# Six of ten node tiles normalised from a transposed copy of x, with their statistics broadcast through DRAM

**Profile.** The page is one execution under the profiler, slowest core; times in us unless marked ns, Lnnn a source line. Parts: engine busy times, 40 slices in busy tenths (PEclk is TensorE's granted clock), DMA queues, the critical chain, the costliest instruction groups (busy, mean ns, idle before and its releaser), DMA issues.

```text
span 486.4 us, 9576 instructions
## 1 busy us (share of the span) xinstructions
PE 458.8 (94%) x2748; PEld 389.7 (80%) x2748; DVE 398.0 (82%) x967; ACT 326.3 (67%) x783; POOL 179.1 (37%) x173
## 2 busy tenths in 40 slices
PE   3999999999899799999999999989999999999993
PEld 2788788789776477778887888878999999999983
DVE  5858645476888788896887888789999999999986
ACT  5286465613357868877888885368877887778761
POOL 3319300800400000000000000006899999999993
PEclk9999999999999999999999999999999999999997
DMA  8976332200023422332222211211011111100005
GB/s 309 355 252 216 94 104 64 86 1 2 7 89 100 132 58 79 96 98 67 67 67 73 89 51 34 77 34 55 2 32 34 32 34 33 34 11 3 0 10 203
DMA packets 34026, 38.75 MB, mean 80 GB/s; under 512 B 2350, under 2 KB 23246, under 8 KB 33968
## 3 DMA queue, kind: packets, MB, share of 16 engines
q1 hardware_dynamic: 33696, 37.69, 24.7%
q10 hardware_dynamic: 272, 0.36, 0.2%
HBM read 31.16 MB, written 6.89 MB: 78 GB/s over the span
## 4 chain that ended last, share of the span: by engine, by line
PE 70%; DVE 15%; issue 5%; ACT 5%; DVEq 2%; DMA 1%; SPq 1%
PE ps L1332 25%; PE ps L1624 20%; PE ps L1640 10%; PE ps L1428 5%; PE ps L1552 4%; DVE key_hot L1088 2%; DMA x_sb<-in_x 1%; PE ps L1348 1%; DVE lo_hot L1084 1%; PE ps L1322 1%; PE ps L1484 1%; DVE stats L899 1%; PE ps L1419 1%; DVE xn L912 1%; DVE x_sb L1216 1%
## 5 line engine op out<-in xcount | busy, mean ns | idle before, releaser
L568 POOL TENSOR_TENSOR up_s<-gate_s,up_s 128x512 f32<-128x512 f32 (+2 forms) x33 | 36.1, 1095 | 198.9 <-DVE up_s L1260 198.9
L1624 PE MATMUL ps<-xnT_h,t_w 128*128 128x384 f32 (+2 forms) x264 | 94.1, 357 | 1.2 <-DVE gate_s L1260 0.9
L1624 PE MATMUL ps<-xnT_l,t_w 128*128 128x384 f32 (+2 forms) x264 | 92.8, 352 | 0.0
L577 POOL TENSOR_TENSOR accT<-down_s,accT 128x512 f32<-128x512 f32 (+2 forms) x62 | 68.1, 1100 | 9.9 <-ACT down_s L819 8.8
L1084 DVE TENSOR_TENSOR lo_hot<-iota,edge 125x256 f16<-125x256 f16 x122 | 51.3, 421 | 22.8 <-PE ps L1428 14.0
L1332 PE MATMUL ps<-w_h,xnT_h 128*128 128x512 f32 (+1 forms) x160 | 66.3, 414 | 2.8 <-ACT ps L755 2.2
L1260 DVE SCALAR_TENSOR_TENSOR gate_s<-ps,sc,gate_s 128x512 f32<-128x512 f32 (+2 forms) x99 | 63.7, 644 | 1.1 <-ACT gate_s L819 0.5
L1332 PE MATMUL ps<-w_l,xnT_h 128*128 128x512 f32 (+1 forms) x160 | 63.7, 398 | 0.0
L1260 DVE SCALAR_TENSOR_TENSOR up_s<-ps,sc,up_s 128x512 f32<-128x512 f32 (+2 forms) x99 | 63.6, 642 | 0.0
L1332 PE MATMUL ps<-w_h,xnT_l 128*128 128x512 f32 (+1 forms) x160 | 63.3, 396 | 0.0
L1088 DVE TENSOR_SCALAR key_hot<-iota,edge 125x320 f16<-125x320 f16 x244 | 62.2, 297 | 0.1
(11 more groups left out here) (165 smaller groups left out, 1022.0 us busy)
## 6 DMA issues: line engine op xcount, KB each, us to landing
piece<-in_L_ffn_w_gate SPq DMA_DIRECT2D x11, 256.0 KB, 3.9
piece<-in_L_ffn_w_up SPq DMA_DIRECT2D x11, 256.0 KB, 3.7
piece<-in_L_ffn_w_down SPq DMA_DIRECT2D x11, 256.0 KB, 3.8
raw_f<-in_L_ffn_w_gate SPq DMA_DIRECT2D x11, 256.0 KB, 2.8
raw_f<-in_L_ffn_w_up SPq DMA_DIRECT2D x11, 256.0 KB, 2.9
ternary_gate_up<-t_out SPq DMA_DIRECT2D x22, 128.0 KB, 2.9
raw_f<-in_L_ffn_w_down SPq DMA_DIRECT2D x11, 256.0 KB, 3.1
tb_w<-ternary_gate_up SPq DMA_DIRECT2D x11, 256.0 KB, 2.8
```

What stands on the lines that cost most here:

```text
L568: pool.tensor_tensor(up_s[:, full_of(t) % 3, 0:w], gate_s[:, full_of(t) % 2, 0:w], up_s[:, full_of(t) % 3, 0:w], ALU.mult).then_inc(hid_re ...
L577: pool.tensor_tensor(acc_rows(t, slot), down_s[:, (add_turn(t, slot) - 1) % 3, 0:c1 - c0], acc_rows(t, slot), ALU.add).then_inc(added, 1)
L1624: last = pe.matmul(group_rows(t, slot), t_w[:, j % 3, part, n, :], xnT[q][:, n, c0:c1], start=(q == 0), stop=(q == 1))
```

**Starting point.**

| what | value |
|---|---|
| profiled execution, own time | 488.25 us |
| its span in the trace | 486.4 us |
| TensorE, VectorE, ScalarE, GpSimd busy | 94%, 82%, 67%, 37% of the span |
| chain that ended last | TensorE 70%, VectorE 15%, issue 5%, ScalarE 5% |
| DMA rate in the first four of 40 slices (12.16 us each) | 309, 355, 252, 216 GB/s |
| a 128 KB store of ternary weights, issue to landing | 2.9 us |
| a 256 KB piece load, issue to landing | 3.7 to 3.9 us |

**Computes.**

```python
xn = (x - mean(x)) / sqrt(var(x) + 1e-5)          # per row
q, k, v = split(xn @ w_qkv)                       # heads of 64
kf, qf = elu(k) + 1, elu(q) + 1
y = (qf @ (kf^T v)) / (qf . sum(kf) + 1e-6)
x = x + gnn(xn, src, dst) + y @ w_proj + b_proj
x = x + ffn(layernorm(x))                         # weights rounded to -1, 0, 1 times a group mean of |w|
```

**Patch.** Tiles 4 to 9 are no longer normalised as rows and transposed. SyncE loads columns 512 to 1249 of a transposed copy of x (512 x 738 numbers, 1.51 MB) behind the loads of x. Their means and reciprocal deviations (128 x 12 numbers) are written to DRAM from ScalarE's queue at its step 3, and read back to all partitions as 6144 bytes each (768 KB), in SyncE's queue behind the first three pieces. GpSimd subtracts the mean (tiles 4 and 5 before its work on the Q weights, 6 to 9 behind it), VectorE multiplies by the reciprocal deviation (tile s+1 at the end of step s, ahead of `edge_parts` at step 5), and then ScalarE and VectorE make the high and low parts from SBUF in place of PSUM.

```diff
@@ -77,7 +77,7 @@
 PASSES = [(0, 0), (0, 1), (1, 0)]
 
 
-def gnn_mix_ffn_kernel(nc, x, src, dst, W_self, W_neigh, b, w_qkv, w_proj, b_proj, w_gate, w_up, w_down, t_gu, t_dn, outT):
+def gnn_mix_ffn_kernel(nc, x, src, dst, W_self, W_neigh, b, w_qkv, w_proj, b_proj, w_gate, w_up, w_down, xT, t_gu, t_dn, row_stats, outT):
     ctx = ExitStack()
     with ctx:
         arena = 16512
@@ -102,6 +102,18 @@
         pn = [at("pn_h", [P, NT, D + 2], F32R, R1), at("pn_l", [P, NT, D], F32R, R1 + 20576)]
         R2 = R1 + 41056
         qfT = at("qfT", [P, KC, N], F32, R2)
+
+        COLUMN_TILES = range(4, NT)
+        X0 = COLUMN_TILES[0] * P
+        xt = at("xt", [P, KC, N - X0], F32, R2)
+        NC = len(COLUMN_TILES)
+        row_bc = at("row_bc", [P, P, 2, NC], F32, R2 + 12288)
+
+        def columns(i):
+            return slice(i * P - X0, i * P - X0 + ROWS[i])
+
+        def column_stat(i, q):
+            return row_bc[:, 0:ROWS[i], q, i - COLUMN_TILES[0]].unsqueeze(1).to_broadcast([P, KC, ROWS[i]])
 
         key_hot = at("key_hot", [P, TAIL + RCH, KEYS], F16, WB)
         lo_hot = at("lo_hot", [P, TAIL + RCH, P], F16, WB + 10240)
@@ -146,6 +158,7 @@
         mv2 = at("mv2", [P, 2, 2], F32, small + 224)
         col = at("col", [P, 16], F32, small + 256)
         rdeg = at("rdeg", [P, NT], F32, small + 416)
+        stat_c = at("stat_c", [P, 2, NC], F32, small + 320)
         eps_c = at("eps_c", [P, 1], F32, small + 480)
         ones_f = at("ones_f", [P, 2], F32, small + 512)
         rz = at("rz", [P, 2, KC, 2], F32, small + 640)
@@ -185,6 +198,8 @@
         t_done = sem("t_done")
         th_ready = sem("th_ready")
         xnT_ready = sem("xnT_ready")
+        xt_in, st_out, bc_in = sem("xt_in"), sem("st_out"), sem("bc_in")
+        rstd_ready, xc_ready, xv_ready = sem("rstd_ready"), sem("xc_ready"), sem("xv_ready")
         wh_ready = sem("wh_ready")
         kv_high, k_low, v_low = sem("kv_high"), sem("k_low"), sem("v_low")
         w_ready = sem("w_ready")
@@ -431,6 +446,7 @@
                     sp.dma_start(raw_w[:, blk, k], rows[:, k]).then_inc(first_in[blk][k], 16)
             for g in range(1, len(X_LOADS)):
                 load_x(g)
+            sp.dma_start(xt[:, :, :], xT[:, X0:N].rearrange("(k p) n -> p k n", p=P)).then_inc(xt_in, 16)
             sp.dma_start(bp_bc[:, :], b_proj.partition_broadcast(P)).then_inc(bias_in, 16)
             sp.dma_start(edge_i[:, 0, :], src.rearrange("(m e) -> m e", e=UNIT)).then_inc(edge_in, 16)
             sp.dma_start(edge_i[:, 1, :], dst.rearrange("(m e) -> m e", e=UNIT)).then_inc(edge_in, 16)
@@ -443,7 +459,12 @@
 
             for blk in range(2, 6):
                 if blk == 4:
-                    for p in range(6):
+                    for p in range(3):
+                        load_piece(p)
+                    sp.wait_ge(st_out, 16)
+                    sp.dma_start(row_bc.rearrange("b p q i -> b (p q i)"),
+                                 row_stats.rearrange("p n -> (p n)").partition_broadcast(P)).then_inc(bc_in, 16)
+                    for p in range(3, 6):
                         load_piece(p)
                 if blk == 5:
                     for p in range(6, PIECES):
@@ -536,11 +557,26 @@
                                               w_of(blk, 0)[:, k, :].bitcast(F32), ALU.subtract)
                 last.then_inc(w_ready, 1)
 
+            def centred(i):
+                if i == COLUMN_TILES[0]:
+                    pool.wait_ge(xt_in, 16)
+                    pool.wait_ge(bc_in, 16)
+                pool.tensor_tensor(xt[:, :, columns(i)], xt[:, :, columns(i)],
+                                   column_stat(i, 0),
+                                   ALU.subtract).then_inc(xc_ready, 1)
+
+            for i in COLUMN_TILES[:2]:
+                centred(i)
             w_low(Q_)
+            for i in COLUMN_TILES[2:]:
+                centred(i)
 
             pool.wait_ge(bias_in, 16)
             for i in range(NT):
-                pool.wait_ge(xn_ready, i + 1)
+                if i in COLUMN_TILES:
+                    pool.wait_ge(stat_done, len(STAT_GROUPS))
+                else:
+                    pool.wait_ge(xn_ready, i + 1)
                 pool.tensor_tensor(x_sb[0:ROWS[i], i, :], x_sb[0:ROWS[i], i, :], bp_bc[0:ROWS[i], :],
                                    ALU.add).then_inc(xb_ready, 1)
             pool.wait_ge(acc_done, NT)
@@ -618,6 +654,14 @@
                 act.wait_ge(done, i + 1)
                 act.activation(dest[0][:, :, cols(i)], ps[:, T_BANK + i % 2, :].rearrange(
                     "p (k n) -> p k n", k=KC)[:, :, 0:ROWS[i]], ACT.Copy).then_inc(ready, 1)
+
+            def column_high(i):
+                act.wait_ge(xv_ready, i - COLUMN_TILES[0] + 1)
+                act.activation(xnT[0][:, :, cols(i)], xt[:, :, columns(i)], ACT.Copy).then_inc(th_ready, 1)
+
+            def stats_out():
+                act.wait_ge(rstd_ready, 2)
+                act.dma_start(row_stats, stat_c.rearrange("p q i -> p (q i)")).then_inc(st_out, 16)
 
             def k_exp(i):
                 r = ROWS[i]
@@ -647,8 +691,12 @@
             std(1)
             std(2)
             for s in range(2, NT + 2):
-                if s < NT:
+                if s in COLUMN_TILES:
+                    column_high(s)
+                elif s < NT:
                     high_T(s, t_done, xnT, th_ready)
+                if s == 3:
+                    stats_out()
                 if s == 4:
                     w_high(Q_)
                 k_exp(s - 2)
@@ -904,6 +952,9 @@
                 i0, i1 = STAT_GROUPS[g]
                 dve.wait_ge(std_done, g + 1)
                 step(dve.reciprocal(rstd[:, i0:i1], rstd[:, i0:i1]))
+                if g == len(STAT_GROUPS) - 1:
+                    dve.tensor_copy(stat_c[:, 0, :], mv[:, COLUMN_TILES[0]:NT, 0]).then_inc(rstd_ready, 1)
+                    dve.tensor_copy(stat_c[:, 1, :], rstd[:, COLUMN_TILES[0]:NT]).then_inc(rstd_ready, 1)
 
             def layer_norm(i):
                 r = ROWS[i]
@@ -1021,13 +1072,28 @@
                 step(dve.tensor_scalar(sc[:, :], sc[:, :], 1.0 / P, Q_EPS, ALU.mult, ALU.add))
                 dve.reciprocal(rinv[:, :], sc[:, :]).then_inc(rinv_ready, 1)
 
+            def column_scaled(i):
+                dve.wait_ge(xc_ready, i - COLUMN_TILES[0] + 1)
+                dve.tensor_tensor(xt[:, :, columns(i)], xt[:, :, columns(i)],
+                                  column_stat(i, 1),
+                                  ALU.mult).then_inc(xv_ready, 1)
+
+            def column_low(i):
+                dve.wait_ge(th_ready, i + 1)
+                dve.tensor_tensor(xnT[1][:, :, cols(i)], xt[:, :, columns(i)], xnT[0][:, :, cols(i)].bitcast(F32),
+                                  ALU.subtract).then_inc(xnT_ready, 1)
+
             for s in range(2, NT + 2):
-                if s < NT:
+                if s in COLUMN_TILES:
+                    column_low(s)
+                elif s < NT:
                     low_T(s, th_ready, xnT, xnT_ready)
-                if s + 2 < NT:
+                if s + 2 < COLUMN_TILES[0]:
                     layer_norm(s + 2)
                 k_feature(s - 2)
                 abs_sums(s - 2)
+                if s + 1 in COLUMN_TILES:
+                    column_scaled(s + 1)
                 if s == 5:
                     edge_parts()
                 if s == NT:
@@ -1387,7 +1453,7 @@
                         pe.wait_ge(v_ready, i - 1)
                     last = node_rows(i, V_, V_BANK + i % 2, parts=v_low if i == 0 else None)
                     last.then_inc(v_done, 1)
-                if s < NT:
+                if s < COLUMN_TILES[0]:
                     pe.wait_ge(xn_ready, s + 1)
                     if s >= 2:
                         pe.wait_ge(xnT_ready, s - 1)
@@ -1688,8 +1754,11 @@
         a = _np.ascontiguousarray(inputs[name])
         arrays[f"in_{name}"] = a
         args.append(nc.dram_tensor(f"in_{name}", a.shape, _mybir.dt.from_np(a.dtype), kind="ExternalInput").ap())
+    arrays["x_columns"] = _np.ascontiguousarray(inputs["x"].T)
+    args.append(nc.dram_tensor("x_columns", (D, N), _mybir.dt.float32, kind="ExternalInput").ap())
     args.append(nc.dram_tensor("ternary_gate_up", (FT, 2, P, D), _mybir.dt.bfloat16, kind="Internal").ap())
     args.append(nc.dram_tensor("ternary_down", (FT, P, D), _mybir.dt.bfloat16, kind="Internal").ap())
+    args.append(nc.dram_tensor("row_stats", (P, 2 * 6), _mybir.dt.float32, kind="Internal").ap())
     args.append(nc.dram_tensor("out_0", (D, N), _mybir.dt.float32, kind="ExternalOutput").ap())
     gnn_mix_ffn_kernel(nc, *args)
     r = _run(nc, [arrays], core_ids=[0])
```

**Forecast.** TensorE, nearly gapless in the first stage, would wait for late statistics: tile 4 6.2 us late, less 0.9 us for two transposes, leaves about 5.4 us of loss reaching the end; 493.8 us predicted, range 490.5 to 498.0.

**Outcome.** Slower: a run takes 3.1% more time than it did.

The changed kernel takes 503.06 us (502.1 to 504.3) against 487.94 us for the kernel before in the same comparison, a ratio of 1.031 (95% interval 1.029 to 1.0329): 15.1 us slower. Its profiled execution took 502.88 us, with a span of 501.0 us against 486.4.

A forecast was written before the change was run, and what follows sets the result against it.

The forecast's parts named there:

- The six transposes saved: First stage on TensorE: six transposes removed, 0.44 us each, 2.6 us in all; only two, 0.9 us, lie behind tile 4.
- ScalarE's first piece of feed-forward weights: Behind the transposed copy's load, which puts 4.3 us in front: the piece moves from 24.92 to about 29.2 us.
- the statistics: Leave at about 32.1 us, behind tile 3's copy on ScalarE, and arrive through DRAM near 39 us.
- Store and read-back: The statistics' way through DRAM: 2.9 us for a store, some 4 us for the 768 KB read back.
- VectorE's feature of tile 2: First stage: ready near 45.2 us, where TensorE accumulated that tile at 38.85, so 6.3 us late.
- The step that failed: VectorE waits for GpSimd's tile 6 until near 50 us; edge list 7.5 us; tile 4's feature near 60.1, 6.2 late.
- Early arrival as the way to the other side: Broadcast lands before TensorE needs tile 4, VectorE never waits, transposes are saved: 485.5 us; faster was given 0.07.
- lateness by itself: First stage: late statistics delay tiles 2 and 4 by 6.3 and 6.2 us, not made up; about 5.4 us loss remains.

**Why the direction was right and the size wrong.**

The main cause of the 15.1 us: VectorE became the limit of the first stage, and beside GpSimd's now unbroken work it took about twice as long (10 us), starting some 6 us late because the statistics came late through DRAM. With the statistics late and GpSimd's subtractions and bias additions cut to two columns the kernel took 493.04 us; with numbers of x broadcast early in place of the statistics and GpSimd's work whole 497.11 us; with both edits 487.37 us; the change itself 503.06 us. From 487.37 to 503.06 us it is 15.7 us, 9.7 and 6.0 or 5.7 and 10.0 by either way round.

- The six transposes saved at 0.44 us each, 2.6 us in all, were forecast as mostly hidden, with 0.9 us counted. They are worth what was said: at full clock tiles follow each other in 6.45 us where it was 6.88. But the whole does not show it. With early numbers and short GpSimd work the changed kernel was 1.9 us behind the kernel before with the same short bias additions at tile 2 (40.56 against 38.65 us), still 0.4 us behind at tile 6 (66.47 against 66.09), and 0.7 us slower in all (487.37 against 486.69). The load of the transposed copy alone, added to the kernel before, cost 2.2 us.
- ScalarE's first piece of feed-forward weights was forecast at 29.2 us and the statistics at 39 us. Right in kind, a little pessimistic: the piece was used from 28.47 us, and the broadcast had landed at 37.6. Store and read-back took 4.1 us each, where 2.9 and 4 were forecast; the store was issued at 29.39, while ScalarE was still at the sums, so it did not wait for them to end, and the forecast had it wait.
- VectorE's feature of tile 2, which TensorE needs to accumulate the tile, was forecast at 45.2 us. It ended at 46.5, though the statistics came 1.4 us early: VectorE's first product (tile 4 times the broadcast deviations) took 2.37 us where 0.7 was taken for it, and the bound of the exponential just before the feature took 1.11 us beside GpSimd's Q weights.
- The step that failed: VectorE was to wait for GpSimd's work on the Q weights and tile 6 until near 50 us, then do an edge list of 7.5 us and reach tile 4's feature at 60.1. The timeline shows VectorE waiting once for a subtraction, for tile 4 (5.5 us), and never for tile 6: it was late with its own work. The product, the bound of the exponential, the low part and the edge list were priced as if GpSimd were not there, or as before. Measured from tile 2's feature to tile 4's: 20.6 us, against 14.9 in the forecast and 10.9 with GpSimd's subtractions and bias additions cut short. That is 5.7 of the 7.0 us by which tile 4 came later than forecast (67.1 against 60.1); tile 2's feature brings the other 1.3.
- A term left out: TensorE's clock. Around its waits of 6.6 and 5.7 us the granted clock, 1.00 in the same stretches with early numbers and short GpSimd work, was 0.77 (39 to 54 us) and 0.80 (54 to 70 us) on the mean. Behind each wait the accumulation took 2.10 us in place of 1.06 and the first matmuls of the next tile 0.63 us in place of 0.39 (the 1.2 GHz level in place of 2.4: the granted clock is 0.50 from 47 to 50 and from 67 to 70 us), and from that accumulation to the next it was 8.2 us in place of 6.45 (75.30 to 81.75 us, the next tile at full clock). The first such tile was hidden in the next wait, the second cost 1.7 us.
- Early arrival as the way to the other side (485.5 us) was not enough: with early numbers and nothing else changed the kernel took 497.11 us.

The direction was right for the reason given: lateness by itself costs 5.7 to 6.0 us, where 5.4 were forecast for the whole loss. That the kernel with late statistics and short GpSimd work measured 493.04 us, so near the forecast of 493.8, is in part luck, as its loss is made up otherwise: tile 2 is 5.1 us late (43.90 us) in place of 6.3, the slow clock behind that wait, which the forecast did not have, makes the next tile 9.1 us long in place of 6.45, and at tile 4 TensorE does not wait at all.

Of the mechanism the traces show this: VectorE's element-wise operations that read only SBUF become up to two to six times as long while GpSimd runs its full-width operations (0.41 to 1.48 us, 0.28 to 1.64, 0.68 to 1.38, 1.08 to 2.05), and those with an input in PSUM (0.69 us) and the sums of one SBUF input (0.68 us) do not change. It is less a slower pace than a wait for the GpSimd operation in flight: in the changed kernel three casts of the edge list, some 0.28 us each with GpSimd idle, end at 59.01, 60.31 and 61.60 us, and the bias additions that were running when they began end at 58.87, 60.16 and 61.46. It goes the other way too: VectorE's product for tile 6 began at 53.74 us, just ahead of a subtraction at 53.89, and took 1.15 us, while the subtraction took 2.42 where the first one took 1.55. The Trainium skill, SBUF — State Buffer, section "SBUF: two separate sides", says that VectorE and GpSimd share one pair of SBUF ports as an exclusive lock held for a whole instruction, which VectorE needs in its two-port modes or for two SBUF inputs against a GpSimd operation that reads SBUF. The traces agree with that split, by the numbers just given; in which mode an operation ran they do not show. Before the change the low part read PSUM and one SBUF input and was out of this; here GpSimd was at work throughout:

```profile
39.68 0.69 DVE L926 TENSOR_TENSOR xnT_l<-ps,xnT_h 128x512 fp32r<-128x512 f32 x1 [2.13 <-ACT xnT_h L619]
```

Taking it from SBUF exposed it.

What stays open: cutting GpSimd's work also shortened the first subtraction and let VectorE's first product start 1.4 us earlier (37.94 against 39.32 us), so not all of the 10 us is slowing, though the chain from feature to feature, 20.6 against 10.9 us, is free of that. The bias additions alone, cut short in the changed kernel, gave 7.4 us; the same cut in the kernel before gave 1.5, so a part of the slowing was paid before the change too.

**What to carry to other kernels.**

Taking work off a saturated engine pays only if the engines that get it have room at that moment: price each VectorE operation by whether GpSimd will be running beside it and whether its inputs lie in SBUF or PSUM, and take the price from rows where the two overlap (a cast of 0.28 us took 1.37 here, about as long as the GpSimd addition beside it). Numbers that go out to DRAM and back (8.2 us here, behind a queue and an in-order program) should be issued as soon as they exist. Where TensorE gets a new wait, look whether the clock falls behind it: it did behind the waits of 6.6 and 5.7 us, and stayed at 1.00 behind the 1.68 us at tile 1 (33 to 40 us).

**What the hardware showed that was not expected.**

- The edge list (six element-wise operations and two reductions) took 2.3 us with GpSimd idle (bias additions cut short, kernel before), 7.5 us beside it before, and 8.7 us after the change.
- With GpSimd idle, VectorE's product with the broadcast numbers (read 48 bytes apart, each used for four blocks) took 1.08 us for 128x512 where the low part of the same tile, from two plain SBUF inputs, took 0.69. Stride and broadcast were not told apart.
- A 6 KB store of 128 short rows took as long as a 768 KB broadcast read: 4.1 us each.
